# Second graph attention and relation products in one block, with the root weight split in dead count columns

## The diff under test

The two blocks become one, and the storage that the relation products had of their own moves into storage that the attention leaves free.

- The root weight is loaded into the columns of `CT` of the first two batches once their counts are used, and one of its parts into the row of `b2`; ScalarE and VectorE split it among the last units of the attention and after its last takes.
- Row tile 0 is turned, and its parts are taken, within the attention, after unit 18, from the normalised rows themselves (`h_out[0]`). Row tiles 1 to 6 are loaded from `h_dram` to `acc` after the attention's last unit. Row tiles 7 to 9 are written to `acc` by ScalarE and turned there.
- The rows of tiles 4 to 6 share one place, and ScalarE waits for the store of one before it writes the next.
- The last unit multiplies and frees its three tiles in the order 2, 0, 1, and the root products of tile 0 use the banks that are free first.
- In the relation loop, the high and low weight parts, the messages and the gathered rows lie elsewhere; its order is the same.

The places, the orders, SyncE and ScalarE, and VectorE, cut to the core:

```diff
-            hR = sb("hR", [P, 2, DIM])
...
+            root_parts = [(CT[:, k, 0:DIM], root_hi[:, k, 0:DIM], root_lo[:, k, 0:DIM]) for k in range(KD - 1)]
+            root_parts.append((b2row, root_hi5[:, :], root_lo5[:, :]))
...
+            later = [None] * BATCH[1][0] + [CT[:, NT - KD:NT, DIM:DIM + P]] * BATCH[1][1]
+            h_out = [later[j] or CT[:, 0:KD, j * P:(j + 1) * P] for j in range(BATCH[2][0])]
+            h_out += [acc[:, j, :].rearrange("p (k n) -> p k n", n=P) for j in range(BATCH[2][0], NT)]
+            wparts = over("wparts", "CT", 0, [P, 2, NT * NP])
...
+            def part(slot, low, k, n):
+                at = PARTS_FROM + (low * KD + k) * DIM
+                return wparts[:, slot, at:at + n * DIM].rearrange("p o n -> p (o n)")
...
+            wraw = region_h[:, NT * DIM:NT * DIM + KD * DIM].rearrange("p (k o) -> p k o", k=KD)
+            gx = [over("edges", "present", 0, [P, DIM], f32)[:, :], region_p[:, EDGES_AT:EDGES_AT + DIM]]
+            mo = CT[:, :, :].rearrange("p k d -> p (k d)")[:, 0:2 * DIM].rearrange("p (u c) -> p u c", c=DIM)
+            TURNED, PRODUCT = (6, 0), (4, 2)
+            FREE_ORDER = (2, 0, 1)
...
+            def order(b):
+                return FREE_ORDER if b == len(BATCH) - 1 else range(BATCH[b][1])
...
+            FIRST_TURN, FIRST_MOVE, FIRST_REST = 2 * NT - 2, 2 * NT, 2 * NT + 1
+            ROOT_HIGH = {UNITS - 5: (0,), UNITS - 4: (1,), UNITS - 3: (2,), UNITS - 2: (3,), UNITS - 1: (4, 5)}
+            ROOT_LOW = {UNITS - 3: 0, UNITS - 2: 1, UNITS - 1: 2}
...
+                    for j in range(BATCH[1][0]):
+                        store(j)
+                    stored(BATCH[1][0])
+                    sp.wait_ge(s_tn, 3)
+                    sp.wait_ge(s_mul2, 2 * NT)
+                    sp.dma_start(CT[:, 0:2, 0:DIM], wroot[:, 0:2, :]).then_inc(s_wr[0], 16)
+                    sp.dma_start(CT[:, 2:4, 0:DIM], wroot[:, 2:4, :]).then_inc(s_wr[1], 16)
+                    sp.dma_start(CT[:, 4, 0:DIM], wroot[:, 4, :]).then_inc(s_wr[2], 16)
+                    sp.dma_start(b2row, wroot[:, KD - 1, :]).then_inc(s_wr[2], 16)
+                    for j in range(BATCH[1][0], BATCH[2][0]):
+                        store(j)
+                    sp.wait_ge(s_used2, UNITS)
+                    sp.dma_start(acc[:, 1, :], h_dram[P:2 * P, :]).then_inc(s_wr[0], 16)
+                    stored(BATCH[2][0])
+                    sp.dma_start(acc[:, 2:BATCH[2][0], :], h_dram[2 * P:BATCH[2][0] * P, :].rearrange("(j p) c -> p j c", p=P)).then_inc(s_wr[1], 16)
+                    sp.dma_start(brow, vector_row(brg, DIM).rearrange("p (k n) -> p k n", k=2)).then_inc(s_biases, 16)
+                    sp.dma_start(wraw[:, :, :], wv[:, 0, :, :]).then_inc(s_w, 16)
+                    for j in range(BATCH[2][0], NT):
+                        store(j)
+                    with sp.Fori(1, RELATIONS) as r:
...
+                        if BATCH[1][0] < j < BATCH[2][0]:
+                            act.wait_ge(s_hs[(j - 1) % 2], 16 * ((j + 1) // 2))
+                        nc.scalar.activation(h_out[j], x2[:, j, :].rearrange("p (k n) -> p k n", n=P), ACT.Relu, bias=nmr2[:, j:j + 1],
...
+                    def move(t, u):
+                        act.wait_ge(s_tn, t + (NT + 3))
+                        act.wait_ge(s_mt, t + (NT + 1))
+                        nc.scalar.copy(ghi[u].rearrange("p k n -> p (k n)"), banks(TURNED[u], DIM)).then_inc(s_tm, 1)
...
+                    def root_high(k):
+                        act.wait_ge(s_wr[k // 2], 16 if k < KD - 2 else 32)
+                        nc.scalar.copy(root_parts[k][1], root_parts[k][0]).then_inc(s_whi, 1)
...
+                        if n == min(ROWS):
+                            act.wait_ge(s_cto, 16)
+                            act.wait_ge(s_fill, 16 * REL_TILES)
                         if n in ROWS:
                             rows_out(*ROWS[n])
                         high(n)
+                        for part_k in ROOT_HIGH.get(n, ()):
+                            root_high(part_k)
+                        if n == FIRST_MOVE:
+                            move(-NT, 0)
+                    move(1 - NT, 1)
                     root(len(BATCH) - 1)
                     for j in range(BATCH[-1][0], NT):
                         rows_out(j, len(BATCH) - 1)
+
+                    tiles = pairs(act)
+                    for j in range(1, NT):
+                        move(j + 1 - NT, (j + 1) % 2)
+                        if j == 1:
+                            split(0, slice(1, 2))
...
+                    def rest(t, u):
+                        dve.wait_ge(s_tm, t + (NT + 1))
+                        v.tensor_tensor(glo[u].rearrange("p k n -> p (k n)"), banks(TURNED[u], DIM),
+                                        ghi[u].rearrange("p k n -> p (k n)").bitcast(f32), ALU.subtract).then_inc(s_tl, 1)
...
+                    def root_low(k):
+                        dve.wait_ge(s_whi, k + 1)
+                        raw, hi, lo = root_parts[k]
+                        v.tensor_tensor(lo, raw, hi.bitcast(f32), ALU.subtract).then_inc(s_wlo, 1)
...
-                    take_batch(len(BATCH) - 1)
+                        if n in ROOT_LOW:
+                            root_low(ROOT_LOW[n])
+                        if n == FIRST_REST:
+                            rest(-NT, 0)
+                    take_nth(2, 0)
+                    take_nth(2, 1)
+                    for k in range(len(ROOT_LOW), KD):
+                        root_low(k)
+                    take_nth(2, 2)
+                    rest(1 - NT, 1)
                     for j in range(BATCH[-1][0], NT):
                         measure(j)
                     norm(len(BATCH) - 1)
```

TensorE:

```diff
+                    def turn_row(j):
+                        if j == 0 or j >= BATCH[2][0]:
+                            pe.wait_ge(s_hb, j + 1)
+                        else:
+                            pe.wait_ge(s_wr[0 if j == 1 else 1], 32)
+                        turn(j - NT, j % 2, lambda k: h_out[0][:, k, :] if j == 0 else acc[:, j, k * P:(k + 1) * P])
...
+                    def products(t, u, slot, between=None):
                         pe.wait_ge(s_tl, t + (NT + 3))
                         pe.wait_ge(s_mo, t + (NT + 1))
                         for k in range(KD):
-                            for n, (g, w_) in enumerate(((ghi, whi), (ghi, wlo), (glo, whi))):
+                            if k == KD - 2 and between:
+                                between()
+                            if slot is None:
+                                if t == -NT:
+                                    pe.wait_ge(s_wlo, k + 1)
+                                hi, lo = root_parts[k][1:]
+                            else:
+                                hi, lo = part(slot, 0, k, 1), part(slot, 1, k, 1)
+                            for n, (g, w_) in enumerate(((ghi, hi), (ghi, lo), (glo, hi))):
                                 for a, w in ((0, 512), (512, 256)):
-                                    last = nc.tensor.matmul(banks(2 + 2 * u, DIM)[:, a:a + w], g[:, u, k, :],
-                                                            w_[:, slot, k, a:a + w].rearrange("p o n -> p (o n)"),
+                                    last = nc.tensor.matmul(banks(PRODUCT[u], DIM)[:, a:a + w], g[u][:, k, :], w_[:, a:a + w],
                                                             start=(k == 0 and n == 0), stop=(k == KD - 1 and n == 2))
                         last.then_inc(s_mt, 1)
...
+                        for place, q in enumerate(order(b) if k == NT - 1 else range(BATCH[b][1])):
...
+                        last.then_inc(s_used2, 1)
+                        if n == FIRST_TURN:
+                            turn_row(0)
...
                     tiles = pairs(pe)
-                    turn(-NT, 16, 0)
-                    pe.wait_ge(s_wlo, 1)
-                    for j in range(NT):
-                        turn(j + 1 - NT, 16 * ((j + 1) // 2 + 1), (j + 1) % 2)
-                        products(j - NT, j % 2, slice(1, 2))
+                    pe.wait_ge(s_tk2, NT - 2)
+
+                    def second_row():
+                        pe.wait_ge(s_tk2, NT - 1)
+                        turn_row(1)
+
+                    products(-NT, 0, None, second_row)
+                    pe.wait_ge(s_tk2, NT)
+                    for j in range(1, NT):
+                        if j < NT - 1:
+                            turn_row(j + 1)
+                        else:
+                            turn_edges(0, 16, 0)
+                        products(j - NT, j % 2, None)
```

More of the change, by code:

```diff
@@ L1285, in gnn_kernel @@
             s_cto = sem("ct_out")
+            edges_tail = sb("edges_tail", [P, DIM - NT * RELATIONS - 2 * NT])
             rden2 = sb("rden2", [P, NT])
             b2row = region_h[:, REST + 2048:REST + 2048 + DIM]
-            hR = sb("hR", [P, 2, DIM])
+            EDGES_AT, ROOT_LAST, PARTS_FROM = 1536, 2304, 3328
```

(164 more changed lines are left out.)

160 lines of the change are left out of this document (16 added, 144 removed).

## The program it belongs to

```python
h = gat_layer(h, W2, att_src2, att_dst2, b2, src, dst, heads=1, out_ch=768, concat=True)
x = x + h
h = jnp.maximum(_layernorm(x), 0.0)
# relational layer, 34 relations
agg = segment_sum(h[src], edge_type * n + dst, num_segments=34 * n)
mean = agg.reshape(34, n, -1) / jnp.maximum(cnt, 1.0).reshape(34, n, 1)
h1 = jnp.einsum('rni,rio->no', mean, W_rel) + h @ W_root + b_rgcn
```

## The kernel as it stood

| | |
|---|---|
| median of 3 runs | 2475.6 us (2460.09 to 2475.6) |
| profiled execution, its span | 2472.44 us, 2470.3 us |
| PE busy | 2264.0 us, 92% |
| PEld busy | 1826.2 us, 74% |
| DVE busy | 1445.3 us, 59% |
| ACT busy | 701.9 us, 28% |
| POOL busy | 691.8 us, 28% |

### One profiled run, no edit

How to read it: one execution, slowest core, us unless ns; L and a number is a source line. 1 busy time by engine, 2 the same in 40 slices (tenths; PEclk the granted TensorE clock), 3 DMA queues, 4 the chain that set the end, 5 groups by cost and what they waited for, 6 DMA issues and landing times. The chain is left out here.

```text
span 2470.3 us, 45924 instructions
## 1 busy us (share of the span) xinstructions
PE 2264.0 (92%) x14397; PEld 1826.2 (74%) x14442; DVE 1445.3 (59%) x2081; ACT 701.9 (28%) x995; POOL 691.8 (28%) x686
## 2 busy tenths in 40 slices
PE   7989898588888897699999999999999998999999
PEld 4666653588857776588888888888888884555878
DVE  8789979999967785334444444444444433433322
ACT  4257621355521234213222222222222210000210
POOL 0000000000037377034444444442111107775000
PEclk9999999799998999799999999999999998999999
DMA  4000012011027421435566556655556529887022
GB/s 169 1 2 0 3 43 84 25 43 44 22 55 281 154 109 60 178 115 191 187 213 211 190 181 199 218 192 193 179 204 215 192 96 347 295 303 242 1 76 72
DMA packets 129472, 344.86 MB, mean 140 GB/s; under 512 B 26583, under 2 KB 46082, under 8 KB 129272
## 3 DMA queue, kind: packets, MB, share of 16 engines
q1 hardware_dynamic: 72330, 161.85, 19.0%
q0 software_dynamic: 37168, 127.24, 15.8%
q10 hardware_dynamic: 19902, 54.81, 5.7%
HBM read 254.27 MB, written 89.56 MB: 139 GB/s over the span
## 5 line engine op out<-in xcount | busy, mean ns | idle before, releaser
L1696 PE MATMUL PS<-whi,ghi 128*128 (+1 forms) x1752 | 461.4, 344 | 0.0
L1696 PE MATMUL PS<-whi,glo 128*128 (+1 forms) x1752 | 454.6, 341 | 0.0
L1696 PE MATMUL PS<-wlo,ghi 128*128 (+1 forms) x1752 | 448.6, 337 | 0.0
L178 POOL DMA_INDIRECT slot_of<-slot_table,slot_at x176 | 188.5, 1071 | 793.0 <-DMA slot_table<-region_x 708.1
L1580 ACT CAST ghi<-PS 128x768 fp32r<-128x768 f32 x147 | 117.8, 802 | 745.9 <-issue 350.9
L1545 POOL DMA_INDIRECT region_h<-h_dram,rtab x137 | 148.4, 1083 | 578.6 <-PE PS L1682 562.9
L1696 PEld LDWEIGHTS PS<-wlo,ghi 128*128 128x128 f32 x1752 | 266.3, 188 | 39.6
L1696 PEld LDWEIGHTS PS<-whi,glo 128*128 128x128 f32 x1752 | 267.7, 188 | 37.4
L1696 PEld LDWEIGHTS PS<-whi,ghi 128*128 128x128 f32 x1752 | 268.9, 189 | 35.6
L1626 DVE TENSOR_TENSOR glo<-PS,ghi 128x768 fp32r<-128x768 f32 x147 | 140.8, 958 | 248.8 <-ACT ghi L1580 248.8
L1639 DVE COPY region_h<-PS 128x768 f32<-128x768 f32 x136 | 129.9, 955 | 245.4 <-PE PS L1696 241.0
(11 more groups left out here) (309 smaller groups left out, 3104.3 us busy)
## 6 DMA issues: line engine op xcount, KB each, us to landing
wraw<-in_L_gnn_W_rel_dram SPq DMA_DIRECT2D x34, 2304.0 KB
msg_dram<-region_h ACTq DMA_DIRECT2D x136, 384.0 KB
msg_dram<-CT SPq DMA_DIRECT2D x54, 384.0 KB
region_p<-m_rows SPq DMA_DIRECT2D x16, 640.0 KB, 4.8
ct_dram<-CT SPq DMA_DIRECT2D x1, 6400.0 KB, 28.7
region_h<-ct_dram SPq DMA_DIRECT2D x10, 640.0 KB, 4.7
region_p<-in_L_gnn_W_dram SPq DMA_DIRECT2D x2, 3072.0 KB, 11.4
region_h<-uv_rows SPq DMA_DIRECT2D x8, 640.0 KB, 3.7
```

Of the source, the lines that this page charges most:

```text
L178: pool.indirect_dma_start(result[:, t:t + 1], None, table, bass.IndirectOffsetOnAxis(index[:, t:t + 1], 0)).then_inc(done[c % 2], 16)
L1696: last = nc.tensor.matmul(banks(2 + 2 * u, DIM)[:, a:a + w], g[:, u, k, :], w_[:, slot, k, a:a + w].rearrange("p o n -> p (o n)"), start=( ...
```

## Measured

The edit saved 1.4% of the run time.

The changed kernel took 2435.3 us (median of 4 runs, 2434.67 to 2440.35), the kernel before 2472.77 us beside it (4 runs, 2460.09 to 2475.6). The ratio is 0.9856 with a 95% interval of 0.9823 to 0.9888: 1.4% faster. The span of the profiled execution went from 2470.3 to 2433.0 us, 37.3 us less. PE is busy for 2267.2 us (93%), PEld 1830.8 (75%), DVE 1444.8 (59%), ACT 701.0 (29%) and POOL 689.3 (28%): the work is nearly the same, and what went is idle time.

The account below looks back on a forecast made before the run. TensorE was taken to bound the region from the second attention through the relation loop. 39 + 2 - 4 - 1 - 5 = 31 us, less 2 us for overlooked waits, gave 2446 us, 1.2% faster, range 2432 to 2463 us.

Parts of the forecast that it names:

- the largest term: TensorE's gap between the second attention and the root products: the change was to take out 39 us.
- Three costs come back: Losses against the gain: 4 us on the attention's end, 0.8 us for the first turning, 5 us of TensorE stalls.
- the attention's end: End of second attention: ScalarE's waits for stores of rows sharing one buffer, plus six root copies, 4 us; first turning 0.8.
- the turning of row 0: First turning, moved into the attention before its end: costs 0.8 us there.
- Spares some 2 us of slow first products: At the first root products after the gap: some 2 us of slow products saved.
- stalls another 5 us: Root tiles: reloading rows 2 to 6 and splitting relation 0 ahead of row 3's high part stall TensorE 5 us.
- a slower loop as the way to lose: Relation loop: moved operands might cost 0.4 us a tile, 54 us, about 2501 us; slower by over 1% had chance 0.07.
- The 2 us taken off for waits overlooked: Allowance on the whole sum: 2 us subtracted from the 31 us gain for unforeseen waits.

## Review

### Why the prediction was right in direction and range, and where its terms missed

The forecast was 2446 us, 1.2% faster; 2435.3 us and 1.4% came.

**The main cause is the gap on TensorE between the second attention and the root products: 39.6 us from the last attention matmul to the first root product before, 0.35 us after.** That was the largest term, put at 39 us and measured at 39.3. Runs show that two things empty it, in about equal parts. With one block, but the root weight loaded after the attention and no row brought back before all ten were stored, the gap was 21.7 us and the time 2453.33 us: merging alone takes 17.9 us out of the gap. The other 21.4 us go because rows and weight are ready when the attention ends. The rows are what counts there: with the weight early and the rows late the kernel took 2453.68 us, with the rows early and the weight late 2439.27, with both early 2435.3. A weight that is late alone leaves a gap of 7.0 us; beside late rows it costs nothing.

The Trainium skill ("DMA: Bandwidth & Descriptors", Rules for kernel authors) advises to issue a transfer early, compute, and wait for it late. The trace agrees: the root weight's first load was issued at 938.07 us and first read at 956.35, and no engine waited for it.

**"Three costs come back": the attention's end was put 5 us later (4 for ScalarE's waits and the root copies, 0.8 for the turning of row 0) and became 1.9 us longer.** The waits of ScalarE for the stores of rows 4 and 5 were seen rightly; they were 1.57 and 1.48 us. TensorE waited 0.56, 0.81 and 0.72 us at the heads of three units, 2.1 us in all; the start of that batch, idle 1.5 us instead of 2.1, gave 0.6 back, and the turning cost 0.57. The 4 us were too much because the copies and the waits for stores don't add up. Two runs with late rows differ only in the weight, split within the attention or after it. With the copies in the attention TensorE waited 0.55, 0.79 and 0.73 us; without them the first wait was gone and the others were 0.80 and 0.73, while ScalarE's waits for the stores grew from 1.54 and 1.49 us to 2.29 and 2.22. The attention took 121.6 us with the copies and 120.7 without, so six copies cost TensorE 0.9 us; two of them ran in time that ScalarE would have waited anyway.

**"Spares some 2 us of slow first products, stalls another 5 us": put together, the root tiles were to take 3 us more, and they took 6.0** (69.8 us from the first root product to the loop's first turning before, 75.8 after; in a second trace of the kernel before they took 71.7). The 5 us had no row behind them; the waits were the two forecast, for the reload of rows 2 to 6 (1.82 us) and for row 3's low part, behind the split of relation 0 (2.42 us), 4.2 us together. The step that failed is that the slow products are spared. They moved. Before, row 0's product ran from 1014.21 to 1021.81 us, 1.2 us longer than row 1's, from 1022.38 to 1028.82. In the changed kernel row 0's is not slow, but row 3's ran from 1002.07 to 1010.05 us, 1.6 us longer than row 1's, which ran from 985.51 to 991.85. Besides, the turning of row 1 (0.57 us) now lies behind the first root product. That makes 5.2 of the 6.0 us; the rest is not split up here.

The windows show the clock granted to TensorE around the second wait, and within the slow part:

```profile
984.00:998.00 14.00, 13.09 (x79) 11.67 (x80) 7.53 (x12) 8.18 (x9) 1.89 (x2) 1.00 0.76 277
998.00:1006.00 8.00, 5.58 (x27) 4.70 (x26) 5.74 (x6) 1.41 (x2) 0.00 (x0) 0.82 0.55 180
1006.00:1052.00 46.00, 46.00 (x277) 40.80 (x277) 11.49 (x13) 4.81 (x6) 6.62 (x7) 0.99 0.14 47
...
1003.20:1005.50 2.30, 2.30 (x9) 2.01 (x8) 0.54 (x1) 0.00 (x0) 0.00 (x0) 0.50 0.98 394
```

After the wait of 1.82 us the clock stayed full. In the stretch with the wait of 2.42 us it is 0.82 on average: TensorE stood, ran two pairs of matmuls at the full pace (1002.07, 1002.52) and then slow ones, with a clock of 0.50 between 1003.20 and 1005.50 us. The Trainium skill ("TensorE: Matmul & The Clock Gate", What's actually happening) names two states of the gate, 1.2 and 2.4 GHz. The trace agrees: the 0.82 is a mean of a part at 0.50 and the rest at 1.00. The records show the same: a pair of matmuls starts 0.56 to 0.64 us after the last one in the slow part (1002.87, 1003.99, 1004.62) and 0.35 us after it later. No run moves the split of relation 0 behind row 3's parts, so what these 4 us of wait and slow clock would give back is not shown.

**The relation loop was taken as fixed at 949 us, with a slower loop as the way to lose; it was 5.0 us shorter.** This term was missing from the sum. The trace of before that the sum rested on was one of several paces: 6.90 us a tile up to the 44th of 136, 7.01 after it, and 7.01 throughout in the second trace of the same kernel. With the changed kernel's places the loop took 936.9 us in the traces of the changed kernel and of three variants of it, from its first turning to its last, against 941.9 and 946.8 us in the two traces of the kernel before. So the 5 us are a gain over that execution of the kernel before and not a term of the change that could have been read from its one trace, and the 37.3 us of the profiled pair can't be taken as the change's worth to the microsecond: 23 runs of the kernel before lie between 2457.74 and 2477.78 us. Against the median of the later 19, 2463.22 us, the changed kernel's 2435.3 would be 27.9 us or 1.1% less. The fear that the loop would lose 0.4 us a tile didn't come true.

The 2 us taken off for waits overlooked weren't needed. The terms as measured: 39.3 (gap) - 1.9 (attention) - 6.0 (root tiles) + 5.0 (loop) + 0.9 (the attention began that much earlier) = 37.3 us, the difference of the spans. The last term is no gain of the change that a run shows: the two traces of the kernel before differ by 3.7 us there (856.33 and 852.65). Without the last two the change gives 31.4 us by the first trace of before, and 39.3 - 2.4 - 4.1 = 32.8 by the second. The prediction's sum was 31 before the 2 us came off. That it came so near is in part luck: it had the attention's end 3 us too dear and the root tiles 3 us too cheap, and the two cancelled.

### What to carry to other kernels

Where one stage's rows go out to memory and come back for the next stage, look at the whole gap on the engine that bounds both: here some half of it went when the two blocks became one and their loads no longer stood behind a block's end, and the other half was the wait for the last rows; work on rows that were finished earlier covered that second half. Of several things that the next stage needs, bring the latest forward first; the root weight alone early gave nothing as long as the rows were late (2453.68 us against 2453.33). Before counting on a few microseconds in a long loop, compare two traces of the same kernel.

### What was not expected of the hardware

A stream of matmuls without a single idle record has more than one steady pace at a granted clock of 1.00: 6.90 or 7.01 us a tile for the same 42 matmuls in the kernel before, with one step between them at about 1381 us in one execution and none in the other (949.00 us of TensorE's work in the 949.00 us from 1083 to 2032 in the first). In the slower pace it is the products of the low row parts (`glo`) that stretch: pairs of matmuls that start 0.36 us before the next one instead of 0.34 or 0.35. In the changed kernel the two halves of the buffers have paces of their own, 6.97 and 6.91 us. The cause is open.
